# Row-group attention in a fused attention and expert kernel: shift rows sent from ScalarE's queue, the second projection in its own bank, and results taken in the slot that makes them

### What is the reference?

```python
q1, q2, k1, k2 = heads(x @ q1_w), ...        # 16 heads of 8 channels
v = heads(v_w, 16)                           # 16 channels per head
att1 = softmax(where(causal, q1 @ k1.T * scale, -inf))
att2 = softmax(where(causal, q2 @ k2.T * scale, -inf))
y = (att1 - lam * att2) @ v
y = (y - mean(y)) / sqrt(var(y) + EPS) * (1 - LAMBDA_INIT)
x = layernorm(x + y.reshape(B, T, 256) @ c_w)
x = layernorm(x + experts(x))                # not touched
```

### What does the change do?

The send of the shift rows moves from SyncE's program to ScalarE's (slots 2 and 8). The second projection (j = 1) goes to `n_bank` instead of `y_bank`, waits for the save of the values and not for the low part of the first projection, and moves from slot 6 to slot 5. Each of the four results of `attend` is saved in the same slot, transposed in the next slot, and combined by VectorE there, one or two slots earlier than before. The transposition of the next input moves from slot 8 to slot 6 and its split with it; the head-norm steps on GpSimd and VectorE move one or two slots earlier; the x loads and the spreads are regrouped on SyncE.

```diff
 # SyncE
...
-            def send_shift(n, o):
-                sp.wait_ge(shift_saved, 2 * n + o + 1)
-                sp.dma_start(q_stack[n % 4][ROWS:P:32, 2 * o:2 * o + 2, :].bitcast(F32), shift_rows[o][:].bitcast(F32)
-                             ).then_inc(shift_in[o], 16)
             for n in range(2):
...
                 for s in range(SLOTS):
-                    if s == 9 and live(i + 4):
-                        sp.wait_ge(xT_ready, i + 3)
-                        sp.dma_start(x_in[i % 2][:], x_t[i + 4]).then_inc(x_in_loaded[i % 2], 16)
                     if s == 1 and live(i - 3):
...
                         sp.dma_start(x_res[:], x_t[i - 3]).then_inc(x_res_loaded, 16)
-                    if s == 2 and live(i - 1):
-                        send_shift(i - 1, 1)
-                    if s == 6 and live(i + 2):
-                        spread_high(i + 2, 0)
-                        spread_low(i + 2, 0)
-                    if s == 8 and live(i + 2):
-                        spread_high(i + 2, 1)
-                    if s == 8 and live(i):
-                        send_shift(i, 0)
-                    if s == 8 and live(i + 2):
-                        spread_low(i + 2, 1)
                     if s == 4 and live(i - 4):
...
                         sp.dma_start(t["x1"][:, NQT * n:NQT * n + NQT, :], x1[:]).then_inc(x1_stored, 16)
+                    if s == 4 and live(i + 4):
+                        sp.wait_ge(xT_ready, i + 3)
+                        sp.dma_start(x_in[i % 2][:], x_t[i + 4]).then_inc(x_in_loaded[i % 2], 16)
+                    if s == 5 and live(i + 2):
+                        for j in range(2):
+                            spread_high(i + 2, j)
+                            spread_low(i + 2, j)
             sp.wait_ge(x1_stored, 16 * B)
...
 # GpSimd
...
                         residual_rstd(i - 4)
+                    if s == 4 and live(i - 2):
+                        square_heads(i - 2)
                     if s == 6 and live(i - 2):
-                        square_heads(i - 2)
-                    if s == 7 and live(i - 2):
                         heads_rstd(i - 2)
...
 # ScalarE
...
                     act.wait_ge(stack_in[j][(n - 1) % 4], STACK_IN * ((n - 1) // 4 + 1))
-                nc.scalar.activation(part_hi[j][:], y_bank, ACT.Copy).then_inc(part_hi_done, 1)
+                nc.scalar.activation(part_hi[j][:], (y_bank, n_bank)[j], ACT.Copy).then_inc(part_hi_done, 1)
...
+            def send_shift(n, o):
+                act.wait_ge(shift_saved, 2 * n + o + 1)
+                act.dma_start(q_stack[n % 4][ROWS:P:32, 2 * o:2 * o + 2, :].bitcast(F32), shift_rows[o][:].bitcast(F32)
+                              ).then_inc(shift_in[o], 16)
             def save_y(n, g):
...
                 high_part(n, 0)
+                save_v(n)
                 high_part(n, 1)
-                save_v(n)
             high_x(2)
...
                         exponential(i - 1, s)
-                    if s == 1 and live(i - 2):
+                    if s == 0 and live(i - 2):
                         save_y(i - 2, 2)
+                    if s == 1 and live(i - 1):
+                        save_shift(i - 1, 1)
+                    if s == 2 and live(i - 2):
+                        save_y(i - 2, 3)
                     if s == 2 and live(i - 1):
-                        save_shift(i - 1, 1)
-                    if s == 3 and live(i - 2):
-                        save_y(i - 2, 3)
+                        send_shift(i - 1, 1)
+                    if s == 3 and live(i + 2):
+                        save_v(i + 2)
                     if s == 4 and live(i + 2):
-                        save_v(i + 2)
+                        high_part(i + 2, 0)
                     if s == 5 and live(i + 2):
-                        high_part(i + 2, 0)
-                    if s == 7 and live(i + 2):
                         high_part(i + 2, 1)
+                    if s == 6 and live(i + 3):
+                        high_x(i + 3)
+                    if s == 7 and live(i):
+                        save_shift(i, 0)
                     if s == 7 and live(i - 3):
...
                     if s == 8 and live(i):
-                        save_shift(i, 0)
-                    if s == 9 and live(i - 1):
+                        send_shift(i, 0)
+                    if s == 8 and live(i - 1):
                         save_y(i - 1, 0)
-                    if s == 9 and live(i + 3):
-                        high_x(i + 3)
-                    if s == 11 and live(i - 1):
+                    if s == 10 and live(i - 1):
                         save_y(i - 1, 1)
...
 # VectorE
...
                 dve.wait_ge(part_hi_done, 2 * n + j + 1)
-                nc.vector.tensor_sub(part_lo[j][:], y_bank, part_hi[j][:]).then_inc(part_done, 1)
+                nc.vector.tensor_sub(part_lo[j][:], (y_bank, n_bank)[j], part_hi[j][:]).then_inc(part_done, 1)
...
                 for s in range(SLOTS):
+                    if s == 5 and live(i + 2):
+                        low_part(i + 2, 0)
                     if s == 6 and live(i + 2):
-                        low_part(i + 2, 0)
-                    if s == 8 and live(i + 2):
                         low_part(i + 2, 1)
-                    if s == 10 and live(i + 3):
+                    if s == 7 and live(i + 3):
                         low_x(i + 3)
...
                     if s == 1 and live(i - 2):
-                        combine(i - 2, 1)
+                        combine(i - 2, 2)
                     if s == 3 and live(i - 2):
-                        combine(i - 2, 2)
+                        combine(i - 2, 3)
                     if s == 4 and live(i - 4):
                         normalize(i - 4)
-                    if s == 5 and live(i - 2):
-                        combine(i - 2, 3)
-                    if s == 7 and live(i - 2):
+                    if s == 6 and live(i - 2):
                         variance(i - 2)
+                    if s == 9 and live(i - 1):
+                        combine(i - 1, 0)
+                    if s == 9 and live(i - 3):
+                        residual(i - 3)
                     if s == 10 and live(i - 3):
-                        residual(i - 3)
-                    if s == 11 and live(i - 3):
                         count(i - 3)
                     if s == 11 and live(i - 1):
-                        combine(i - 1, 0)
+                        combine(i - 1, 1)
...
 # TensorE
...
                 pe.wait_ge(x_in_loaded[n % 2], 16 * (n // 2 + 1))
-                wait(pe, nT_saved, n - 5)
+                wait(pe, combined, QUADS * (n - 4))
                 if n in (1, 2):
...
                 else:
-                    pe.wait_ge(part_done, 2 * n + 1)
+                    pe.wait_ge(v_saved, n + 1)
+                dst = (y_bank, n_bank)[j]
                 for m in range(2):
-                    last = product3(y_bank[:, m * T:(m + 1) * T], w_hi[:, 2 * j + m, :], w_lo[:, 2 * j + m, :],
+                    last = product3(dst[:, m * T:(m + 1) * T], w_hi[:, 2 * j + m, :], w_lo[:, 2 * j + m, :],
                                     xT_hi[:], xT_lo[:], m == 0)
...
                 pe.wait_ge(xT_saved, n + 1)
-                if n == 1:
-                    pe.wait_ge(v_saved, 1)
+                if n in (1, 2):
+                    pe.wait_ge(part_done, 2 * n)
                 wait(pe, shift_saved, 2 * (n - 2))
...
                 if o == 0:
-                    wait(pe, v_saved, upto(n + 2))
+                    wait(pe, part_done, 2 * upto(n + 2))
                 else:
...
                     pe.wait_ge(v_saved, n + 1)
-                    pe.wait_ge(part_done, 2 * upto(n + 3))
+                    wait(pe, part_done, 2 * upto(n + 3) - 1)
                 else:
...
                 if g == 0:
+                    wait(pe, nT_saved, n - 1)
                     wait(pe, xT_saved, upto(n + 4))
...
                 wait(pe, combined, QUADS * upto(n + 1))
+                wait(pe, xT_saved, upto(n + 6))
                 for i in range(NQT):
...
                 project(n, 0)
+                values(n)
                 project(n, 1)
-                values(n)
             turn_x(2)
...
                         attend(i - 2, 2)
-                        transpose_y(i - 2, 1)
+                    if s == 1 and live(i - 2):
+                        transpose_y(i - 2, 2)
                     if s == 1 and live(i - 1):
...
                         attend(i - 2, 3)
-                        transpose_y(i - 2, 2)
+                    if s == 3 and live(i - 2):
+                        transpose_y(i - 2, 3)
                     if s == 3 and live(i + 2):
...
                         project(i + 2, 0)
-                    if s == 4 and live(i - 2):
-                        transpose_y(i - 2, 3)
-                    if s == 6 and live(i + 2):
+                    if s == 5 and live(i + 2):
                         project(i + 2, 1)
```

(13 more changed lines are left out.)

### What did one profiled run look like?

The page is one execution under the profiler, slowest core; times in us unless marked ns, Lnnn a source line. Parts: engine busy times, 40 slices in busy tenths (PEclk is TensorE's granted clock), DMA queues, the critical chain, the costliest instruction groups (busy, mean ns, idle before and its releaser), DMA issues. The chain is left out here.

```text
span 1960.6 us, 31167 instructions
## 1 busy us (share of the span) xinstructions
PE 1419.1 (72%) x10601; PEld 894.1 (46%) x10601; DVE 1120.8 (57%) x2792; ACT 896.8 (46%) x1340; POOL 915.6 (47%) x885
## 2 busy tenths in 40 slices
PE   2578877777777677787877788784665559999940
PEld 1344434444444344443444444342444447777730
DVE  2455556656665556556665566552544366666656
ACT  1144434444444344444444344451544338878844
POOL 0024434454445344443445344554566654555566
PEclk9576778877887888778778777876988779999975
DMA  4423433333334433343334333202545454666626
GB/s 65 64 39 51 59 49 42 54 54 59 42 56 54 55 43 50 53 55 50 42 55 57 54 43 53 31 10 84 157 144 162 140 186 176 231 226 225 224 97 195
DMA packets 122838, 175.83 MB, mean 90 GB/s; under 512 B 16197, under 2 KB 76535, under 8 KB 116650
## 3 DMA queue, kind: packets, MB, share of 16 engines
q1 hardware_dynamic: 113594, 156.90, 37.7%
q0 software_dynamic: 9088, 16.94, 2.5%
HBM read 86.17 MB, written 37.92 MB: 63 GB/s over the span
## 5 line engine op out<-in xcount | busy, mean ns | idle before, releaser
L457 DVE TENSOR_REDUCE maxima<-pair 128x2 f32<-128x512 f32 (+1 forms) x768 | 493.4, 684 | 492.9 <-PE pair L648 492.2
L365 ACT ACTIVATE probs<-pair 128x1024 f32<-128x1024 f32 x384 | 393.5, 1025 | 723.4 <-PE pair L637 723.2
L282 POOL TENSOR_SCALAR_AFFINE_SELECT probs<-probs 128x512 f32<-128x512 f32 (+1 forms) x384 | 301.2, 790 | 751.6 <-ACT probs L365 751.0
L629 PE MATMUL pair<-k_stack,q_stack 24*128 24x256 f32 (+1 forms) x2048 | 256.8, 352 | 224.1 <-DMA q_stack<-shift_rows 158.1
L629 PEld LDWEIGHTS pair<-k_stack,q_stack 24*128 24x128 f32 x2048 | 179.5, 222 | 337.7 <-issue 217.2
L682 PE MATMUL pair<-probs,v_aug 128*32 128x512 f32 (+1 forms) x2048 | 270.9, 662 | 20.6 <-DVE part_lo L441 18.8
L637 PE MATMUL pair<-q_stack,k_stack 25*128 25x128 f32 (+1 forms) x2048 | 257.3, 356 | 5.5 <-ACT probs L365 5.4
L1386 DVE TENSOR_TENSOR h_lo<-h,h_hi 128x512 fp32r<-128x512 f32 x220 | 159.2, 724 | 177.3 <-ACT h_hi L1195 177.2
L1117 POOL DMA_INDIRECT y_dram<-y_row,xin x156 | 154.0, 987 | 136.8 <-DVE y_row L1344 97.0
L648 PE MATMUL pair<-causal,ident_bf 128*128 128x256 bf16 (+1 forms) x768 | 207.5, 359 | 0.0
L295 POOL TENSOR_TENSOR y_rstd<-y_veps,neg_half 128x32 f32<-128x32 f32 x32 | 173.7, 5429 | 25.9 <-DVE y_veps L489 25.9
(11 more groups left out here) (191 smaller groups left out, 2372.6 us busy)
## 6 DMA issues: line engine op xcount, KB each, us to landing
w_block<-w_dram SPq DMA_DIRECT2D x39, 1024.0 KB, 5.0
q_stack<-part_hi SPq DMA_DIRECT2D x256, 64.0 KB
k_stack<-part_hi SPq DMA_DIRECT2D x256, 64.0 KB
xin<-xs_dram SPq DMA_DIRECT2D x39, 260.0 KB, 4.6
q_stack<-part_lo SPq DMA_DIRECT2D x128, 64.0 KB
k_stack<-part_lo SPq DMA_DIRECT2D x128, 64.0 KB
rec<-x_dram SPq DMA_DIRECT2D x16, 512.0 KB, 6.7
w_dram<-fw_stage SPq DMA_DIRECT2D x8, 1024.0 KB, 5.3
```

Source lines behind the costliest of these rows:

```text
L282: nc.gpsimd.affine_select(out=v, in_=v, compare_op=ALU.is_ge, fill=0.0, base=0, pattern=[[0, v.shape[1]], [1, P]], channel_multiplier=-1). ...
L365: nc.scalar.activation(probs[s // 6][:, s % 6].rearrange("p b q -> p (b q)"), exp_pair[:].rearrange("p b q -> p (b q)"), ACT.Exp, scale=SC ...
L457: nc.vector.reduce_max(dst, src, AX.X).then_inc(max_done, 1)
L629: mm(max_bank[(c + b) % 3][:, a * w:(a + 1) * w], q[r, g, at:at + P], k[r, g, m * T:m * T + w], start=(a == 0), stop=False, skip_group_che ...
```

### What were the times without the change?

| | us |
|---|---|
| median of 3 runs | 1968.27 |
| lowest and highest of them | 1963.81, 5379.15 |
| the profiled execution's own time | 1962.39 |
| its span | 1960.6 |
| PE busy in the span | 1419.1 (72%) |
| DVE busy | 1120.8 (57%) |
| ACT busy | 896.8 (46%) |
| POOL busy | 915.6 (47%) |

### Faster or slower?

Run time went down by 16.6%.

The changed kernel takes 1639.08 us (median of 4 runs, 1633.63 to 1641.74) against 1966.55 us before: a ratio of 0.8335, 95% interval 0.8303 to 0.8367, so 327.5 us or 16.7% less. The kernel before had been run a fourth time by then, and one of its four runs, at 5379.15 us, stands far off the other three (1963.81 to 1968.27). The profiled execution has a span of 1635.1 us at a mean granted clock of 0.887 of full speed, against 1960.6 us at 0.801.

The account below looks back on a forecast made before the run. TensorE was taken to set the attention's pace, idle at each sequence's head. From 1968 us, 158 (shift rows), 73 (low parts) and 96 (clock), together 327, came off and 70 came back: 1711 us, predicted as 1710, between 1655 and 1800.

Parts of the forecast that it names:

- the direction: Whole kernel: faster by over 2% at a chance of 0.91, within 2% at 0.06, slower at 0.03.
- the main wait: TensorE before the scores, mostly slot 0: 158.1 us waiting for the shift rows, nearly all expected to go.
- what the higher clock gives back: TensorE's half-clock matmuls after idle times: about 3.1 us less an iteration, some 96 us over 31 iterations.
- the new waits: VectorE, exponential bank pair, sends in ScalarE's stream, transposes close behind saves: 2.2 us an iteration, about 70 us back.
- The reason it gave: Shift-row send: queued behind twelve spreads and eight more; on ScalarE's queue behind nothing, four slots before it is needed.
- The waits for the low parts: Second projection 54.3 us, attend of slot 8 18.8 us: an own bank removes most of these 73.1 us.
- The other side: Send on ScalarE still late, two new waits cancel the bank's 73 us: about 1970 us; within 2% had 0.06.

### Why the prediction had the direction and the main wait, and came out too high

The forecast was 1710 us, between 1655 and 1800; 1639 us were measured, below the range. The main wait was named rightly. Two terms of the sum failed: what the higher clock gives back was put at 96 us and was 144, and the new waits were put at 70 us and were 45.

**The main cause of the outcome is the place of one small DMA.** In the kernel before, the 16 KB of shift rows were started behind eight 64 KB spreads of k (the DMAs that fill `k_stack`) that SyncE's program had in front of them, and landed too late for slot 0. Exchanging these two statements, and nothing else, took the kernel from 1966 to 1748 us, 218 of the 327 us. In the changed kernel, a send from SyncE behind these spreads gave 1911 us and ahead of them 1638: 273 us for the same exchange. The prediction named this wait, 158.1 us, as the largest term and had nearly all of it gone; one wait of 4.1 us was left.

**The reason it gave was only half right.** It said that on ScalarE's own queue the send lies behind nothing. What counts is when it starts and how much the DMA engines have under way by then. On the old queue it was started at 673.34, though the rows had been saved by 666.14, and the scores could begin 10.0 us after the start. With the sends alone moved to ScalarE's queue, one slot behind their saves, one of them still took 7.5 us with an empty queue, beside the spreads, and the kernel took 1831 us with 61.0 us of waits left. The same sends right behind their saves gave 1749 us, as did the exchange on SyncE (1748 us). The changed kernel with the send on SyncE ahead of k's spreads took 1638 us, as the changed kernel does. So the own queue was one way to the earlier start and not a gain in itself. By the Trainium skill ("DMA: Bandwidth & Descriptors", "Issuing engines are not separate DMA queues") issuing from several engines saves only issue time; the runs agree.

**What makes the send slow is the spreads beside it.** The traces record when each DMA raises its semaphore. In the kernel before, the first send of a sequence, started among the spreads, landed 9.7 us after its start (median of the 30 sequences whose iteration has spreads); the second send, 16 KB on the same queue too but started when the spreads were done, landed after 1.8 to 1.9 us in all 32. So did the first send of the last two sequences, beside which no spreads are left. And the time goes with what all queues together moved meanwhile: 9.7 us and some 720 KB in the kernel before, 8.1 us and 660 KB on ScalarE's queue one slot late, 7.0 us and 460 KB there right behind the save, 6.8 us and 440 KB on SyncE's queue after the exchange, 5.4 us and 380 KB in the changed kernel.

**The waits for the low parts** were put at 73.1 us and did go, but for 9.3 us at the start of the kernel, where TensorE now waits for the saved values instead. They were not the bank's alone: the changed kernel with one bank for both projections, and all slots moved, took 1663 us and had 32.5 us of them, so on top of the moved slots the second bank is worth 24 us. The moves of slots do more: from the sends alone on ScalarE right behind their saves (1749 us) to sends and slots with one bank (1663 us) is 85 us, with TensorE's waits for the exponential down from 63.5 to 14.6 us, those for the low parts of the projections from 77.9 to 32.5 us, and its busy time from 1343.9 to 1305.8 us, while new waits for VectorE give some of it back. No run moved single slots, and none gave the second bank to the kernel before, so which of the moves does it, and what the bank is worth without them, stay open. With the send left late, bank and slots together brought only 56 us (1911 against 1966).

**The clock term was too small.** The prediction took 96 us: two attends of a sequence (the products of probabilities and values) at 1.29 us, one behind the stall of slot 0 and one behind the wait for the low part in slot 8, and half a microsecond of the rest. TensorE's busy time fell by 143.7 us for the same matmuls. The mix was off too. Slot 0's attends went from 2.60 to 1.50 us in the mean, as the prediction had it. Slot 8's did not: 2.66 us before and 2.71 after, slow in 32 of 32, although the 18.8 us of waits just ahead of them were gone. So the attends gave 39.9 us in all (270.9 to 231.0), half of what was taken for them. The rest, 103.8 us, was taken at 16; of it the two groups of score matmuls gave 47.5 us, the mask matmuls 16.4, the transposes of the attends' results 14.8 and the output projection 9.9. What keeps slot 8 slow stays open; after the exchange on SyncE alone, with 25.3 us of waits for the low part still ahead of these attends, only 16 of 32 were slow.

**What was to come back was too large.** The prediction had 231 us of waits gone and 70 us of new ones, 161 net; TensorE's idle time fell by 181.8 us. VectorE's maxima rose by 39.8 us, a wait for the low part of x came with 23.2 us and the 9.3 us for the saved values, but waits for the exponential fell from 43.5 to 14.8 us, which the prediction did not have: with smaller rows, some 45 us came back. These two steps, 48 us of clock and 21 us of waits, make 69 of the 71 us by which the forecast was off.

**The other side** that the prediction gave, that a send on ScalarE would still land late because it shares busy DMA engines and leave the kernel at 1970 us, held in its mechanism (7.5 us, and 61.0 us of waits when sent a slot late) and failed in its size: sent in time, the rows have the four slots that they need.

What stays open is how the spreads hold up a DMA on a queue of its own. The Trainium skill ("DMA: Bandwidth & Descriptors", "Queues, rings and completion order") says that each DMA engine takes turns between queues by packets, and that the semaphore's increment lands only after every earlier write of that engine, across its queues; no run here separates the two.

### What carries over to other kernels?

When a small DMA that something urgent waits for is late, compare three times in the trace: when its data was ready, when it was started, and when it landed; a start that trails the data by microseconds is a matter of program order on the issuing engine, and exchanging two statements may give all that another queue gives. A send put on a compute engine's queue belongs right behind the instruction that makes its data, because one slot later it waits for that engine's next work (here 82 us, 1831 against 1749). To see whether a small DMA is slow by itself or by its neighbours, look for the same DMA at a quiet time of the same trace. When a stall at the head of an iteration goes, count the slow-clock matmuls behind it over all lines and not only in the longest group.

### What did the runs show of the hardware?

- A 16 KB DMA between places in SBUF landed 1.8 to 1.9 us after its start with next to nothing beside it (the second send of all 32 sequences in the kernel before). Among 64 KB spreads it took 9.7 us in the median with twenty of them ahead on its own queue, 6.8 us with twelve ahead, and 7.0 us on another queue with nothing ahead, started right behind its save.
- SyncE needs 0.70 us to start each 64 KB spread (eight in 5.62 to 5.65 us), so eight in front of a send put off its start by 5.6 us.
- The wait just ahead of an attend does not tell its clock. With no wait right ahead of them, the attends of slot 8 of the changed kernel were slow in 32 of 32. In the run with the sends alone on ScalarE, one slot after their saves, these two stand 33 us apart in TensorE's timeline, the longer wait before the faster one:

```profile
603.13 1.50 PE L682 MATMUL pair<-probs,v_aug 128*32 128x512 f32 x16 [1.08 <-DVE part_lo L441]
...
636.48 2.79 PE L682 MATMUL pair<-probs,v_aug 128*32 128x512 f32 x16 [0.41 <-DVE part_lo L441]
```
